# A fused transformer block with X loaded in three parts, attention b prepared beside the experts' last tiles, and results stored from two queues

### Which function is being tuned?

```python
x = x + attn_a(LN(x))   # one head, rotary q and k, softmax over 256 keys
x = x + ffn(LN(x))
x = x + attn_b(LN(x))   # 16 heads of 64, causal, output projection w_o
x = x + ffn(LN(x))

def ffn(x):             # 8 experts, the best one for each token
    logits = x @ Wr + br
    idx = argmax(logits); gate = softmax(logits)[idx]
    for ei in range(8):
        h = gelu(x @ W1[ei] + b1[ei], approximate=False)
        out += (h @ W2[ei] + b2[ei]) * gate * (idx == ei)
```

### What was edited?

X is loaded first, in parts of 4, 4 and 24 tiles. The two bf16 constants are cast behind the first step of attention a, and only the routing waits for them. The quarters beside the last expert tiles begin one step earlier (the constant LENT follows), the first transposes of attention b use another bank, and the subtraction that makes WVBl stands in the last of these quarters. A small activation of the next kind is issued ahead of each expert layer and ahead of attention b. Within the first tile steps the parts of the routing stand one by one between the step's operations. In the second expert layer the first four quarters of the result are added beside the last steps and stored ahead of the last gathers; the last gathers and stores are shared between SyncE's and ScalarE's queues.

```diff
-LENT = 20
+LENT = 19
-def expert_steps(eng, step, first=0, beside=None):
...
-        if beside is not None and NL <= s < NL + 4:
-            beside(s - NL)
+def x_bank(s):
+    return T_BANK if fixed(s) and s == 0 else ONCE_BANK
+
+def expert_steps(step, first=0, beside=None):
+    for s in range(first, NL + 5):
+        step(s, s % RING)
+        if beside is not None and NL - 1 <= s < NL + 3:
+            beside(s - (NL - 1))
# SyncE
+            def store(q0, q1):
+                for q in range(q0, q1):
+                    sp.wait_ge(x_done, q + 1)
+                    sp.dma_start(ov[:, 4 * q:4 * q + 4, :], X[:, 4 * q:4 * q + 4, :]).then_inc(s_out, 16)
+            sp.dma_start(X[:, 0:4, :], xv[:, 0:4, :]).then_inc(s_x0, 16)
             sp.dma_start(CST[:, :], cst).then_inc(s_cst, 16)
             sp.dma_start(IDS[:, :], ids).then_inc(s_ids, 16)
-            sp.dma_start(X[:, 0:4, :], xv[:, 0:4, :]).then_inc(s_x0, 16)
             sp.dma_start(WQK[:, :, :], wqk_a).then_inc(s_wa, 16)
             sp.dma_start(ROPE[:, :, :], rope).then_inc(s_wa, 16)
+            sp.dma_start(X[:, 4:8, :], xv[:, 4:8, :]).then_inc(s_x1, 16)
             sp.dma_start(WVA[:, :], wv_a).then_inc(s_wa, 16)
...
-            sp.dma_start(X[:, 4:NT, :], xv[:, 4:NT, :]).then_inc(s_x1, 16)
+            sp.dma_start(X[:, 8:NT, :], xv[:, 8:NT, :]).then_inc(s_x2, 16)
...
                     for kk in (k - 1, k):
+                        if kk == 3:
+                            store(0, 4)
...
-                        for q in range(4) if kk == 3 else (0,):
+                        for q in range(2) if kk == 3 else (0,):
...
-            for q in range(8):
-                sp.wait_ge(x_done, q + 1)
-                sp.dma_start(ov[:, 4 * q:4 * q + 4, :], X[:, 4 * q:4 * q + 4, :]).then_inc(s_out, 16)
+            store(4, 6)
# ScalarE
+            def load_table(function):
+                nc.scalar.activation(unread[:, :], half[:, :], function)
...
                 route(GROUPS * layer + 1)
-                expert_steps(act, step, 0, first_quarter if layer == 0 else None)
+                load_table(ACT.Gelu)
+                expert_steps(step, 0, first_quarter if layer == 0 else None)
...
             experts(0)
-            peeled(attn_b, 1, 4)
...
+            load_table(ACT.Exp)
+            peeled(attn_b, 1, ROUTE2_AT - 1)
...
             experts(1)
+            act.wait_ge(returned[3], 16 * NJ)
+            for q in (2, 3):
+                nc.scalar.dma_start(TOK[:, GT + 4 * q:GT + 4 * q + 4, 0:D], ytv[:, 4 * q:4 * q + 4, :]).then_inc(
+                    last_gathered[q], 16)
+            for q in (6, 7):
+                act.wait_ge(x_done, q + 1)
+                nc.scalar.dma_start(ov[:, 4 * q:4 * q + 4, :], X[:, 4 * q:4 * q + 4, :]).then_inc(s_out, 16)
# VectorE
+                parts = route(GROUPS * layer + 1)
+                def part():
+                    next(parts, None)
                 def step(s, u):
+                    part()
...             # add the bias of tile s - 5
+                    part()
...             # pick W1 for tile s - 2
+                    part()
...             # pick W2 for tile s - 2
+                    if fixed(s) and layer == 1 and 0 <= s - (NL + 1) < 4:
+                        quarter(s - (NL + 1))
+                    part()
...             # copy in tile s
-                done = 0
-                for i, _ in enumerate(route(GROUPS * layer + 1), 1):
-                    if i in STEP_BEHIND[layer]:
-                        step(done, done % RING)
-                        done += 1
-                expert_steps(dve, step, done, first_quarter if layer == 0 else None)
+                for _ in range(AHEAD[layer]):
+                    next(parts)
+                woven = -((AHEAD[layer] - STEPS) // 4)
+                for s in range(woven):
+                    step(s, s % RING)
+                for _ in parts:
+                    pass
+                expert_steps(step, woven, first_quarter if layer == 0 else None)
             def first_quarter(i):
+                if i == QUADS - 1:
+                    dve.wait_ge(b_wh, 5)
+                    nc.vector.tensor_tensor(one_pass(WVBl[:, :]), WVB, WVBh[:, :], ALU.subtract).then_inc(b_wl, 1)
                 attn_b(0, 0, i, i + 1)
+            def quarter(q):
+                dve.wait_ge(gathered[2] if q < 4 else last_gathered[q - 4], 16)
+                for b in range(2):
+                    combine(4 * q + TPB * b, x_done if b == 1 else None)
...
             experts(0)
-            dve.wait_ge(b_wh, 5)
-            nc.vector.tensor_tensor(one_pass(WVBl[:, :]), WVB, WVBh[:, :], ALU.subtract).then_inc(b_wl, 1)
...
             experts(1)
-            dve.wait_ge(gathered[2], 16)
-            for q in range(8):
-                if q >= 4:
-                    dve.wait_ge(last_gathered[q - 4], 16)
-                for b in range(2):
-                    combine(4 * q + TPB * b, x_done if b == 1 else None)
+            for q in range(4, 8):
+                quarter(q)
# TensorE
             def route(k):
+                pe.wait_ge(s_castb, 1)
...
                     if has(hb):
                         wait(pe, b_v, hb * QUADS + q)
+                        if fixed(s) and s == 1 and q == 0:
+                            pe.wait_ge(f_y, NL)
...
             pe.wait_ge(s_cst, 16)
-            pe.wait_ge(s_castb, 1)
...
             experts(0)
-            pe.wait_ge(f_y, 2 * NJ)
             pe.wait_ge(b_wl, 5)
...
-STEP_BEHIND = ((22, 26, 28), (4, 8, 12, 16, 20, 24, 28))
+AHEAD = (18, 0)
```

More of the change, by code:

```diff
@@ L129, in build @@
         half = sb("half", [P, TPB])
+        unread = sb("unread", [P, TPB])
         WQK = sb("WQK", [P, 4, D])
@@ L211, in build @@
         PS = ctx.enter_context(nc.psum_tensor("PS", [P, 8, 512], F32))
-        s_cst, s_x0, s_x1, s_wa, s_wb, s_wr, s_w1, s_w2, s_xs0 = (
-            sem(n) for n in ("cst_in", "x_first_in", "x_rest_in", "w_attn_a_in", "w_attn_b_in", "w_router_in",
+        s_cst, s_x0, s_x1, s_x2, s_wa, s_wb, s_wr, s_w1, s_w2, s_xs0 = (
+            sem(n) for n in ("cst_in", "x_first_in", "x_second_in", "x_rest_in", "w_attn_a_in", "w_attn_b_in", "w_router_in",
                              "w1_in", "w2_in", "xs_zeroed"))
-        s_castb, s_zero, s_idle = sem("consts_cast"), sem("zeros_set"), sem("idle_set")
+        s_castb, s_half, s_zero, s_idle = sem("consts_cast"), sem("half_set"), sem("zeros_set"), sem("idle_set")
         (a_xT_ps, a_xT, a_qk_ps, a_qks, a_sin, a_rot, a_rope, a_v_ps, a_v, a_scores, a_max, a_nb, a_exp, a_rinv, a_pT_ps, a_pT,
@@ L253, in _ @@
             xv = x.rearrange("b (t p) d -> p (b t) d", p=P)
+            ov = out.rearrange("b (t p) d -> p (b t) d", p=P)
+            def store(q0, q1):
[3 more added lines that the diff above has]
+            sp.dma_start(X[:, 0:4, :], xv[:, 0:4, :]).then_inc(s_x0, 16)
             sp.dma_start(CST[:, :], cst).then_inc(s_cst, 16)
             sp.dma_start(IDS[:, :], ids).then_inc(s_ids, 16)
-            sp.dma_start(X[:, 0:4, :], xv[:, 0:4, :]).then_inc(s_x0, 16)
             sp.dma_start(WQK[:, :, :], wqk_a).then_inc(s_wa, 16)
             sp.dma_start(ROPE[:, :, :], rope).then_inc(s_wa, 16)
+            sp.dma_start(X[:, 4:8, :], xv[:, 4:8, :]).then_inc(s_x1, 16)
             sp.dma_start(WVA[:, :], wv_a).then_inc(s_wa, 16)
@@ L293, in _ @@
                                 last_gathered[q] if kk == 3 else gathered[kk], 16)
-            ov = out.rearrange("b (t p) d -> p (b t) d", p=P)
-            for q in range(8):
-                sp.wait_ge(x_done, q + 1)
-                sp.dma_start(ov[:, 4 * q:4 * q + 4, :], X[:, 4 * q:4 * q + 4, :]).then_inc(s_out, 16)
+            store(4, 6)
             sp.wait_ge(s_out, 8 * 16)
@@ L306, in _ @@
             nc.gpsimd.tensor_copy(TOK[:, :, D].bitcast(I32), IDS[:, 0:NT]).then_inc(s_zero, 1)
-            pool.wait_ge(s_castb, 1)
+            pool.wait_ge(s_half, 1)
             def rstd(ln, n, slot):
@@ L349, in attn_a @@
                     nc.gpsimd.tensor_tensor(rot[:, 1, :], qks[:, :], ROPE[:, 1, :], ALU.mult).then_inc(a_sin, 1)
-            peeled(attn_a, 0, 8)
-            peeled(attn_a, 8, ROUTE0_AT - 1)
+            peeled(attn_a, 0, ROUTE0_AT - 1)
             attn_a(ROUTE0_AT - 1, 0)
@@ L394, in _ @@
             give_back(1)
-            peeled(attn_b, 1, 4)
-            peeled(attn_b, 4, 12)
+            peeled(attn_b, 1, 12)
             attn_b(12, 0)
             attn_b(13, 1, scatter2)
-            peeled(attn_b, 14, 16)
-            peeled(attn_b, 16, 19)
+            peeled(attn_b, 14, 19)
             before_scatters(3)
@@ L547, in attn_b @@
                         act.wait_ge(b_xT_ps, s + 1)
-                        nc.scalar.copy(one_pass(xh[:, u, :]), PS[:, ONCE_BANK, 0:M]).then_inc(b_xT, 1)
+                        nc.scalar.copy(one_pass(xh[:, u, :]), PS[:, x_bank(s), 0:M]).then_inc(b_xT, 1)
                     if has(hb):
@@ L568, in _ @@
             experts(0)
```

(43 more changed lines are left out.)

### What did one profiled run look like?

How to read it: one execution, slowest core, us unless ns; L and a number is a source line. 1 busy time by engine, 2 the same in 40 slices (tenths; PEclk the granted TensorE clock), 3 DMA queues, 4 the chain that set the end, 5 groups by cost and what they waited for, 6 DMA issues and landing times.

```text
span 852.8 us, 22612 instructions
## 1 busy us (share of the span) xinstructions
PE 803.5 (94%) x6860; PEld 694.8 (81%) x6860; DVE 622.8 (73%) x2697; ACT 566.8 (66%) x2041; POOL 438.8 (51%) x771
## 2 busy tenths in 40 slices
PE   7999978999799999999999999999999999789992
PEld 4888747999688888888888888888778888489992
DVE  4789866766577777777777777887777776566774
ACT  2577645666677777777777777767767777356661
POOL 3334564677444544444544544444874544237772
PEclk9999999999999999999999999999999999999997
DMA  9930012313200000000000000000020000003135
GB/s 322 339 110 2 14 41 98 113 55 100 71 3 2 2 2 2 2 1 2 2 2 2 2 2 2 2 3 1 30 94 2 2 2 3 1 25 120 55 103 163
DMA packets 25958, 40.45 MB, mean 47 GB/s; under 512 B 4656, under 2 KB 17584, under 8 KB 24816
## 3 DMA queue, kind: packets, MB, share of 16 engines
q1 hardware_dynamic: 20848, 28.76, 10.3%
q0 software_dynamic: 4992, 10.27, 3.7%
HBM read 20.58 MB, written 18.43 MB: 46 GB/s over the span
## 4 chain that ended last, share of the span: by engine, by line
PE 74%; DVE 9%; POOL 7%; issue 5%; DMA 3%; ACT 1%; SPq 1%; DVEq 0%; POOLq 0%
PE PS L1158 11%; PE PS L1170 10%; PE PS L1149 10%; PE PS L1113 9%; PE PS L1122 9%; PE PS L1201 6%; PE PS L995 5%; PE PS L997 5%; PE PS L996 5%; POOL xs_dram L316 2%; POOL w1b L349 1%; PE PS L1105 1%; DMA X<-in_x 1%; POOL pb L376 1%; POOL rstdA L311 1%
## 5 line engine op out<-in xcount | busy, mean ns | idle before, releaser
L374 POOL TENSOR_SCALAR pb<-pb,rib 128x128 f32<-128x128 f32 x256 | 96.2, 376 | 247.5 <-DVE rib L868 246.9
L859 DVE CUSTOM_DVE_ANT_0 PS<-PS,CST 128x128 f32<-128x128 f32 (+1 forms) x512 | 169.0, 382 | 61.1 <-PE PS L1170 61.1
L873 DVE COPY pT<-PS 128x384 f32<-128x384 f32 x256 | 140.0, 554 | 37.5 <-PE PS L1149 37.3
L515 ACT ACTIVATE pb<-PS,nbb 128x128 f32<-128x128 f32 x256 | 95.1, 372 | 95.0 <-DVE nbb L859 91.4
L489 ACT ACTIVATE yT<-PS,w1b 128x128 f32<-128x128 f32 x368 | 105.3, 370 | 60.8 <-PE PS L1113 60.8
L376 POOL TENSOR_SCALAR pb<-pb,rib 128x256 f32<-128x256 f32 x256 | 123.3, 482 | 0.0
L1149 PE MATMUL PS<-CST,pb 128*128 128x128 f32 x768 | 117.6, 278 | 4.6 <-POOL pb L376 4.1
L517 ACT ACTIVATE pb<-PS,nbb 128x256 f32<-128x256 f32 x256 | 121.4, 474 | 0.0
L1149 PEld LDWEIGHTS PS<-CST,pb 128*128 128x128 f32 x768 | 85.8, 142 | 28.3 <-issue 23.1
L332 POOL DMA_INDIRECT yt_dram<-XY x92 | 91.3, 993 | 32.3 <-issue 24.6
L1158 PE MATMUL PS<-pT,vb 128*64 128x256 f32 (+1 forms) x1024 | 103.2, 339 | 2.1 <-DVE pT L873 1.8
(11 more groups left out here) (134 smaller groups left out, 1698.2 us busy)
## 6 DMA issues: line engine op xcount, KB each, us to landing
xs_dram<-XY SPq DMA_DIRECT2D x4, 1483.5 KB, 13.3
XY<-xs_dram SPq DMA_DIRECT2D x4, 1225.5 KB, 5.8
W1S<-in_W SPq DMA_DIRECT2D x1, 2048.0 KB, 20.3
W2S<-in_W SPq DMA_DIRECT2D x4, 512.0 KB, 7.6
out_dram<-X SPq DMA_DIRECT2D x8, 256.0 KB, 4.2
yt_dram<-XY POOLq DMA_INDIRECT x92, 2.4
XY<-xs_dram SPq DMA_DIRECT2D x4, 258.0 KB, 2.6
xs_dram<-TOK,POS POOLq DMA_INDIRECT x64, 2.3
```

The source lines that it names most:

```text
L859: last = nc.vector.tensor_tensor_reduce(ps, ps, CST[:, m:m + c1 - c0], -SCALE_B, HIGHEST, ALU.add, ALU.min, nbb[:, hh % 4, c0 // P:c0 // P ...
L873: nc.vector.tensor_copy(pT[:, hh % 4, :], PS[:, bank, 0:3 * P]).then_inc(b_pT, 1)
```

### How fast was the old version?

| | us |
|---|---|
| median of 3 executions (852.07 to 854.49) | 854.43 |
| profiled execution, its own time | 854.59 |
| its span in the trace | 852.8 |
| TensorE busy | 803.5 (94%) |
| VectorE busy | 622.8 (73%) |
| ScalarE busy | 566.8 (66%) |
| GpSimd busy | 438.8 (51%) |

### Did it help?

Run time went down by 1.2%.

The changed kernel takes 844.19 us (median of 4 executions, 843.39 to 845.09) against 854.46 us of the kernel before (4 executions, 852.07 to 855.66): ratio 0.9883, 95% interval 0.9868 to 0.9899, or 10.3 us less. The profiled execution took 843.43 us and its span is 841.6 us, 11.2 us less than the 852.8 us of before.

A forecast was written before the change was run, and what follows sets the result against it. TensorE was taken as the limit over the body, with chains between engines, loads and stores setting the time at four seams and the end. Terms summed to 8.0 us, less 1 us held back: 847.4 us, range 843.0 to 852.0.

The forecast's parts named there:

- Start: First X tiles land ahead of the constants, the second four no longer wait for the rest: about 1.7 us less.
- Into attention b: First LayerNorm's transposes, copies and 1.14 us value-weight subtraction move from ahead of the first projection beside last tiles: about 2.3 us.
- The strongest way to the other side: TensorE waits for first LayerNorm's transposes between last expert products, clock lower behind it: 857 us; slower overall had chance 0.04.
- The table load: The 1.28 us on ScalarE ahead of attention b's first exponential is a table load, now issued earlier: 1.2 us less.
- Routing: Same steps behind the same parts, only finer order within a step: 0.5 us less for the second expert layer.
- End: Half the eight stores and their additions go before the last tile is back; less traffic brings the end 2.3 us forward.
- The 1 us held back: Taken off the sum of 8.0 us for gains that turn into waits on the next engine.

### Why was the prediction right in direction and range, and where it was short?

The kernel got 10.3 us faster because TensorE waits less at the places where one stage hands over to the next, and because its granted clock stays up behind the first of them. TensorE has the same number of instructions; between the two traces it is idle 6.2 us less and busy 5.0 us less (803.5 us before, 798.5 us after), the latter where its clock had been below full speed. The span fell by 11.2 us: 3.8 at the start, 1.1 in the ramp of the first expert layer (0.6 of it the clock), 2.4 into attention b, 2.5 in the ramp of the second expert layer, 1.6 at the end. The largest piece is the start, which put alone into the kernel before brought 3.4 us (850.78 against 854.23 us).

The forecast was 847.4 us with a range of 843.0 to 852.0. The sum behind it was 8.0 us, less 1 us held back. That the total came within the range owes something to luck: the start and the routing were 2.1 and 2.5 us too small, the clock's 0.6 us in the first expert layer was not in the sum, and the table load and the end were 1.1 and 0.7 us too large. Step by step:

- **Start, forecast 1.7 us, 3.8 us between the traces. Undersized.** The forecast had the two waits for X, 1.09 and 1.10 us. The first is worth nothing: the first projection starts at 9.52 us, 9.50 before, since it waits for the value weights, now behind the second part of X. The second is worth 1.1 us (transposes at 17.50 instead of 18.64 us). The missing term was the granted clock. Before, it stood at the lower level, 1.2 GHz, from 18 to about 25 us, behind a gap of 2.65 us, and the forecast read the gap as the loss and not the eight projections behind it, which took 3.62 us instead of 2.0. With nine idle matmuls in that gap and the loads unchanged, the clock stayed up, the trace was 3.2 us shorter up to the experts, and the median fell by 1.5 us (interval 0.2 to 2.2 us). The Trainium skill, "TensorE: Matmul & The Clock Gate", Part 1, says that the engine's clock depends on how busy it has just been and takes one of two rates, and that the point of the change varies between executions. These traces agree, with 0.50 and 1.00 in the rows and a level that fell in three of the four traced kernels that kept both the old start and the unfilled gap. How often it falls there is not settled. The median gain of the start (3.4 us) is above the 1.1 us of the load, and part of that will be the clock; part may be loads that land later than in the one trace of before, for in the five traces with the old loads the transposes stood at 18.12 to 20.37 us.
- **Into attention b, the chain ahead of the first projection, forecast 2.3 us, shown 2.3 us net.** With that part alone the stretch from the sixth expert tile to the second expert layer was 2.3 us shorter, and the kernel took 850.92 us. It is 2.8 us at the projection less 0.65 us of a new stall among the last expert tiles, where the copy of the last weights comes late behind VectorE's statistics and an idle 0.57 us ahead of its next operation; the remaining 0.2 us came further on and is not traced. The strongest way to the other side was that TensorE would wait for the transposes between its last products, with the lower clock behind it. There is a stall, but it is the copy's and not the transposes', and the clock stayed at 1.00.
- **The table load, forecast 1.2 us, worth 0.1 us. This step failed.** The 1.28 us stood on the chain of waits, but the maxima that the exponential needs came at 229.0 us and the load ended at 229.6. At most 0.6 us could be saved, and with the load left where it was the stretch from the sixth expert tile to the second expert layer was 2.32 us shorter, against 2.41 with it moved.
- **Routing, forecast 0.5 us, 2.5 us in the second layer and 0.5 us in the first. This step failed most.** The forecast said that the same steps stand behind the same parts and only the order within a step is finer. The order held more, in two ways. VectorE reads each tile's expert number into a register, and the kernel before had that read right ahead of the weights' copy or the bias addition, where VectorE then stood idle 0.45 to 0.66 us in each of five steps while TensorE waited for the copies behind. With that read alone moved up by three routing parts, and nothing woven between, the first nine tiles took 14.81 us against 17.47 before. The changed kernel (14.96 us) has its gain for the most part by another way: VectorE is still idle 0.34 to 0.54 us in five steps (2.3 us in all, 2.7 before), but with parts and copies interleaved its busy time over these tiles fell from 12.6 to 11.6 us, and its idle time from 4.8 to 3.4 us.
- **End, forecast 2.3 us, 1.6 us.** The direction and the reason (less traffic behind the gathers) hold. What was mis-sized is the pair of queues. The early stores, with the last two stores on a second queue, were worth 2.6 us; sharing the gathers between two queues made the first of them land later, so that the additions began 3.52 instead of 2.83 us after the issue. With all four gathers on one queue the end is 1.0 us shorter and the kernel takes 842.82 us. The Trainium skill, "Trainium Kernel Development and Optimization", section Key Constraints, says that DMAs of all queues run on the same 16 engines and that a second issuer saves only issue time. The runs agree, since the last of the four gathers lands 5.7 us after the first issue with two queues and 6.0 us with one. They add that the order of landing can be lost: with two queues the second gather needed landed third, at 5.09 us instead of 3.66.
- **The 1 us held back** for gains turning into new waits answers to 0.65 us of stall and 1.0 us at the gathers; both are already within the figures above.

### What carries over to other kernels?

A gap on TensorE costs its own length and, where the granted clock falls behind it, more in the work that follows (here up to 2.6 us behind a gap of 2.65 us); look at the clock of the next few microseconds before sizing a gap. Put several operations that do not need its value behind a register read: three of them hid it here, one did not. Look in the trace for the idle time, which can move instead of going away. When several transfers must land in the order in which they are used, issue them from one queue and move other traffic ahead of them.

### What did the runs show of the hardware that was not expected?

- At the second load of X TensorE's granted clock fell to 0.50 behind gaps of 2.65, 2.93 and 3.43 us and stayed at 1.00 behind gaps of 2.00 us (same loads) and 1.46 us (changed loads). Some 10 us earlier it fell behind 1.68 and 2.02 us in two traces and stayed up behind 1.64 us in a third, so the length of a gap alone did not decide it. It is a likely part of the 5.0 us scatter of the kernel before (21 executions); with the start changed alone the scatter was 1.1 us (7), with the gap filled and the loads as before 3.1 us (12).
- VectorE's read of a number from SBUF into a register left it idle 0.45 to 0.66 us when the next operation was a copy or a bias addition, 0.34 to 0.54 us when a single routing part or bias addition and then a copy or another part followed, and at most 0.23 us a step when three routing parts followed it. The rows do not show by which mechanism those parts hide it.
- Small parts that depend on each other started 0.20 us apart for 0.17 us of work, while a copy that needs nothing of a part started 0.08 us behind it. Weaving used that: the same 48 VectorE operations kept it busy 11.7 us instead of 12.6. Its stretch was still no shorter than with the early read alone (15.06 against 14.81 us), since most of the read's idle time stayed.
